# Own stage tables, straight counts and halved normalisation steps in a fused image, attention and expert kernel

### Which function is being tuned?

```python
h = p @ W_embed + b_embed + sin_positional_encoding(N, HIDDEN)[None]
for i in range(3):
    hw = h @ W_gcn[i]
    agg = hw * snorm
    agg = agg.at[:, dst].add(hw[:, src] * enorm)
    h = jax.nn.relu(agg + b_gcn[i])
h = h @ W_out + b_out
...
h = jnp.concatenate([h, txt], axis=1)
h = h + attn_ref(layernorm(h), ...)     # softmax over tokens of k, A = k^T q, v A, Wout, layernorm
h = h + ffn_ref(layernorm(h), ...)      # top-2 of 16 experts, h + moe, layernorm
```

### Which lines change?

Six edits are made together. (1) The first stages, the last ones and the rest get tables of their own; before, one set served all. The pixel copies of the second pair go from the first stage to the second. (2) The counts of near edges are made without a branch, as the one-hots come; the branch for far edges follows behind them. (3) The addition of the last shift (`f_beta`, POOL) goes from the attention table to the table of the expert network's end. (4) The second expert matmul works on two pieces of 204 columns for four of 102. (5) The long steps of normalisation, copies and graph work are divided in two halves, each with a slot of its own (index + 10 is the second half). (6) The position table is loaded for 64 partitions in place of 128, from the ACT queue, and that queue's first image loads wait for the two constants; the biases of the experts have a semaphore of their own.

```diff
 ATTENTION = (
-    ("ln_sum", "dve", 0, 0), ("ln_sub", "dve", 0, 0), ("ln_square", "act", 0, 5), ("ln_var", "dve", 0, 0),
...
+    ("ln_sum", "dve", 0, 0), ("ln_sum", "dve", 10, 0), ("ln_sub", "dve", 0, 0), ("ln_sub", "dve", 10, 0),
+    ("ln_square", "act", 0, 0), ("ln_square", "act", 10, 0), ("ln_var", "dve", 0, 0), ("ln_var", "dve", 10, 0),
...
+FIRST_PIXELS = (
+    (("pixels", "act", 0, 65), ("pixels", "act", 1, 66), ("pixels", "act", 2, 68), ("pixels", "act", 3, 68),
+     ("pixels", "act", 4, 71), ("pixels", "act", 5, 72), ("pixels", "act", 6, 73), ("pixels", "act", 7, 77),),
...
+FIRST_ATTENTION = (
+    ("ln_sum", "dve", 0, 0), ("ln_sum", "dve", 10, 5), ("ln_sub", "dve", 0, 9), ("ln_sub", "dve", 10, 12),
+    ("ln_square", "act", 0, 5), ("ln_square", "act", 10, 5), ("ln_var", "dve", 0, 20),
...
@@ run
+                    if ffn == 0:
+                        put(FIRST_ATTENTION, front_step, n + STEPS, 0, 0)
                     if front is not None:
-                        put(ATTENTION, front_step, n, front, par)
+                        put(FIRST_ATTENTION if setup is not None else LAST_ATTENTION if ending else ATTENTION,
+                            front_step, n, front, par)
+                    if setup == 1:
+                        put(FIRST_PIXELS[0], front_step, n + STEPS, ahead, par)
...
@@ tensor
-            pe.wait_ge(s_far, 1)
-            far_pe = pe.value_load(far[0:1, 0:1], min_val=0, max_val=1)
...
+            for j in range(EC):
+                if j == EC // 2:
+                    spread_roots()
+                pe.wait_ge(s_src, j + 1)
+                for t in range(NB - 1):
+                    m = count(near_count(t), t, j, *window(t), first=t % 3 == 0)
+            m.then_inc(s_cnt, NB - 1)
...
+            pe.wait_ge(s_fold, 2)
+            embed(0, 0)
+            embed(0, 1)
+
+            pe.wait_ge(s_far, 1)
+            far_pe = pe.value_load(far[0:1, 0:1], min_val=0, max_val=1)
             with pe.If(far_pe):
...
@@ ffn_step
-                for c in range(4):
+                for c in range(2):
+                    r = slice(2 * TOK * c, 2 * TOK * (c + 1))
                     for e in range(2):
-                        m = mm(O[D * e:D * (e + 1), turn % 2, TOK * c:TOK * (c + 1)], w2s[:, 2 * ep + e, :],
-                               hid[:, (n - 1 + e) % 4, TOK * c:TOK * (c + 1)], start=True, stop=True)
+                        m = mm(O[D * e:D * (e + 1), turn % 2, r], w2s[:, 2 * ep + e, :], hid[:, (n - 1 + e) % 4, r],
+                               start=True, stop=True)
...
@@ scalar
+            act.dma_start(pos[:], c_pos).then_inc(s_wemb, 16)
+            act.wait_ge(s_const, 32)
             for part in range(5, 12):
                 load_image_part(act, 0, part)
...
-                    act.activation(sq[:], xc[:], ACT.Square).then_inc(sems["squared"], 1)
+                    m = act.activation(sq[:, NC * part:NC * (part + 1)], xc[:, NC * part:NC * (part + 1)], ACT.Square)
+                    if part:
+                        m.then_inc(sems["squared"], 1)
```

More of the change, by code:

```diff
@@ L52 @@
 REACH = GRID
+PART = 10
 EPS = 1e-5
@@ new lines @@
+    ("aggregate", "pe", 0, 6), ("graph_relu", "act", 0, 8), ("graph_relu", "act", 10, 10),
+    ("node_mix", "pe", 1, 13), ("node_copy", "act", 1, 18), ("node_copy", "act", 11, 18),
+    ("aggregate", "pe", 1, 25), ("graph_relu", "act", 1, 29), ("graph_relu", "act", 11, 33),
+    ("node_mix", "pe", 2, 31), ("node_copy", "act", 2, 33), ("node_copy", "act", 12, 40),
+    ("aggregate", "pe", 2, 44), ("graph_relu", "act", 2, 45), ("graph_relu", "act", 12, 55),
+    ("tokens", "pe", 0, 56), ("tokens_copy", "dve", 0, 58), ("tokens_copy", "dve", 10, 62),
@@ new lines @@
+FIRST_PIXELS = (
+    (("pixels", "act", 0, 65), ("pixels", "act", 1, 66), ("pixels", "act", 2, 68), ("pixels", "act", 3, 68),
+     ("pixels", "act", 4, 71), ("pixels", "act", 5, 72), ("pixels", "act", 6, 73), ("pixels", "act", 7, 77),),
+    (("pixels", "act", 0, 54), ("pixels", "act", 1, 57), ("pixels", "act", 2, 58), ("pixels", "act", 3, 58),
+     ("pixels", "act", 4, 58), ("pixels", "act", 5, 63), ("pixels", "act", 6, 63), ("pixels", "act", 7, 63),),
+)
+FIRST_GRAPH = (
+    (("node_copy", "dve", 0, 18), ("node_copy", "dve", 10, 30), ("aggregate", "pe", 0, 26),
+     ("graph_relu", "act", 0, 11), ("graph_relu", "act", 10, 36), ("node_mix", "pe", 1, 38),
+     ("node_copy", "act", 1, 47), ("node_copy", "act", 11, 53), ("aggregate", "pe", 1, 49),
+     ("graph_relu", "act", 1, 58), ("graph_relu", "act", 11, 58), ("node_mix", "pe", 2, 58),
+     ("node_copy", "act", 2, 62), ("node_copy", "act", 12, 63), ("aggregate", "pe", 2, 60),
+     ("graph_relu", "act", 2, 63), ("graph_relu", "act", 12, 63), ("tokens", "pe", 0, 63),
+     ("tokens_copy", "dve", 0, 63), ("tokens_copy", "dve", 10, 63),),
+    (("embed", "pe", 0, 0), ("embed", "pe", 1, 6), ("node_copy", "dve", 0, 34), ("node_copy", "dve", 10, 34),
+     ("aggregate", "pe", 0, 42), ("graph_relu", "act", 0, 26), ("graph_relu", "act", 10, 26),
+     ("node_mix", "pe", 1, 42), ("node_copy", "act", 1, 46), ("node_copy", "act", 11, 54),
+     ("aggregate", "pe", 1, 55), ("graph_relu", "act", 1, 61), ("graph_relu", "act", 11, 62),
+     ("node_mix", "pe", 2, 63), ("node_copy", "act", 2, 62), ("node_copy", "act", 12, 62),
+     ("aggregate", "pe", 2, 63), ("graph_relu", "act", 2, 62), ("graph_relu", "act", 12, 63),
+     ("tokens", "pe", 0, 63), ("tokens_copy", "dve", 0, 63), ("tokens_copy", "dve", 10, 63),),
+)
@@ new lines @@
+LAST_GRAPH = (
+    ("embed", "pe", 0, 4), ("embed", "pe", 1, 8), ("node_copy", "dve", 0, 4), ("node_copy", "dve", 10, 8),
+    ("aggregate", "pe", 0, 14), ("graph_relu", "act", 0, 18), ("graph_relu", "act", 10, 21),
+    ("node_mix", "pe", 1, 36), ("node_copy", "act", 1, 38), ("node_copy", "act", 11, 38),
+    ("aggregate", "pe", 1, 36), ("graph_relu", "act", 1, 41), ("graph_relu", "act", 11, 41),
+    ("node_mix", "pe", 2, 44), ("node_copy", "act", 2, 46), ("node_copy", "act", 12, 49),
+    ("aggregate", "pe", 2, 56), ("graph_relu", "act", 2, 58), ("graph_relu", "act", 12, 58),
+    ("tokens", "pe", 0, 60), ("tokens_copy", "dve", 0, 60), ("tokens_copy", "dve", 10, 60),
+)
@@ new lines @@
+LAST_ATTENTION = (
+    ("ln_sum", "dve", 0, -3), ("ln_sum", "dve", 10, 0), ("ln_sub", "dve", 0, 0), ("ln_sub", "dve", 10, 0),
+    ("ln_square", "act", 0, 3), ("ln_square", "act", 10, 3), ("ln_var", "dve", 0, 0), ("ln_var", "dve", 10, 0),
+    ("ln_rstd", "pool", 0, -1), ("ln_apply", "dve", 0, 3), ("ln_apply", "dve", 10, 4), ("x1_turn", "pe", 0, 8),
+    ("x1_copy", "act", 0, 9), ("x1_copy", "act", 10, 10), ("keys", "pe", 0, 10), ("keys_max", "dve", 0, 8),
+    ("keys_exp", "act", 0, 13), ("keys_turn", "pe", 0, 13), ("keys_copy", "dve", 0, 11),
+    ("keys_copy", "dve", 10, 11), ("kx", "pe", 0, 16), ("kx_copy", "dve", 0, 16), ("kq", "pe", 0, 17),
+    ("kq_mask", "dve", 0, 16), ("vkq", "pe", 0, 18), ("vkq_copy", "dve", 0, 16), ("heads", "pe", 0, 18),
+    ("heads_copy", "dve", 0, 18), ("heads_copy", "act", 1, 18), ("heads_turn", "pe", 0, 18),
+    ("heads_turned", "act", 0, 19), ("heads_turned", "act", 10, 19), ("attn_out", "pe", 0, 19),
+    ("attn_bias", "dve", 0, 20), ("attn_bias", "dve", 10, 20), ("ln_square", "act", 1, 21),
+    ("ln_square", "act", 11, 21), ("ln_var", "dve", 1, 22), ("ln_var", "dve", 11, 22),
+    ("ln_rstd", "pool", 1, 21), ("res_gamma", "dve", 0, 24), ("res_gamma", "dve", 10, 24),
+    ("ln_apply", "dve", 1, 27), ("ln_apply", "dve", 11, 28), ("res_beta", "dve", 0, 30),
+    ("res_beta", "dve", 10, 32), ("ln_sum", "dve", 2, 33), ("ln_sum", "dve", 12, 33), ("ln_sub", "dve", 2, 33),
+    ("ln_sub", "dve", 12, 33), ("ln_square", "act", 2, 38), ("ln_square", "act", 12, 38),
+    ("ln_var", "dve", 2, 35), ("ln_var", "dve", 12, 35), ("ln_rstd", "pool", 2, 36), ("ln_apply", "dve", 2, 39),
+    ("ln_apply", "dve", 12, 41), ("x2_hi", "dve", 0, 42), ("x2_hi", "dve", 10, 42), ("x2_lo", "dve", 0, 42),
[3 rows of a table added]
+    ("gates_turn", "pe", 0, 56), ("gates_copy", "act", 0, 57), ("hbeta", "pool", 0, 18),
+)
@@ new lines @@
+LAST_FINAL_0 = (
+    ("f_beta", "pool", 0, 16), ("fold", "pe", 0, 21), ("f_add", "dve", 0, 21), ("fold", "pe", 1, 36),
+    ("f_add", "dve", 1, 35), ("fold", "pe", 2, 51), ("f_add", "dve", 2, 51), ("f_square", "act", 0, 53),
+    ("f_var", "dve", 0, 52), ("f_rstd", "pool", 0, 51), ("f_gamma", "dve", 0, 54), ("f_apply", "dve", 0, 56),
+    ("f_residual", "dve", 0, 56),
+)
+LAST_FINAL_1 = (
+    ("fold", "pe", 3, 4), ("f_add", "dve", 3, 3), ("f_square", "act", 1, 7), ("f_var", "dve", 1, 6),
+    ("f_rstd", "pool", 1, 6), ("f_gamma", "dve", 1, 12), ("f_apply", "dve", 1, 12),
+    ("f_residual", "dve", 1, 20),
+)
@@ L535, in _ @@
             for t in range(NB):
-                m = mm(O[0:TB, t // 4, 128 * (t % 4):128 * (t % 4 + 1)], pos[:, TB * t:TB * (t + 1)], wg[:, 0, :],
-                       start=True, stop=True)
```

(98 more changed lines are left out.)

119 lines of the change are left out of this document (71 added, 48 removed), and 16 rows, old and new, of tables (ATTENTION, FIRST_ATTENTION, LAST_ATTENTION, WEIGHTS).

### What does the profiler show before the change?

One profiled execution on the slowest core, in us unless ns is written; L12 is line 12 of the kernel. 1 busy time (PEld: TensorE's weight loads), 2 busy tenths in 40 slices (PEclk: granted clock), 3 DMA queues, 4 the chain that ended last, 5 costly groups with the idle time before them and its releaser, 6 DMA issues.

```text
span 873.5 us, 21657 instructions
## 1 busy us (share of the span) xinstructions
PE 734.3 (84%) x8818; PEld 596.5 (68%) x8818; DVE 571.2 (65%) x905; ACT 456.0 (52%) x794; POOL 411.6 (47%) x312
## 2 busy tenths in 40 slices
PE   2398674799999989998899699999999878967894
PEld 1397564687778767877688577877778656755683
DVE  3605436737785779566965578577957895678544
ACT  0133432556655567554855475556655654535572
POOL 1100212335664565556554745455645655465565
PEclk9788795899999999998999899999999998979997
DMA  6644352477338763776178634774322233231640
GB/s 81 84 77 90 36 56 20 111 113 111 93 94 110 96 128 85 122 102 140 35 142 96 102 93 117 97 114 118 93 81 79 69 89 92 68 88 37 173 144 22
DMA packets 65683, 80.75 MB, mean 92 GB/s; under 512 B 26130, under 2 KB 49066, under 8 KB 65578
## 3 DMA queue, kind: packets, MB, share of 16 engines
q1 hardware_dynamic: 62562, 76.69, 46.4%
q10 hardware_dynamic: 3016, 2.57, 1.9%
HBM read 75.06 MB, written 4.18 MB: 91 GB/s over the span
## 4 chain that ended last, share of the span: by engine, by line
PE 46%; DVE 22%; issue 10%; DMA 7%; POOL 7%; ACT 6%; SPq 0%; ACTq 0%; POOLq 0%; DVEq 0%
PE expert_ps L741 12%; PE expert_ps L770 11%; PE front L515 4%; POOL st L1275 4%; DVE shared L1224 4%; DVE shared L1103 3%; PE front L638 3%; DMA xt<-in_x 3%; DMA shared<-gates_d 3%; ACT px L814 2%; PE expert_ps L783 2%; POOL shared L1294 2%; PE front L671 2%; PE front L683 2%; PE front L659 2%
## 5 line engine op out<-in xcount | busy, mean ns | idle before, releaser
L1294 POOL TENSOR_TENSOR shared<-shared 128x408 f32<-128x408 f32 x224 | 263.3, 1176 | 246.9 <-DVE shared L1224 237.1
L889 ACT ACTIVATE shared<-expert_ps,b1s 128x408 f32<-128x408 f32 x512 | 286.2, 599 | 150.8 <-PE expert_ps L741 147.3
L741 PE MATMUL expert_ps<-shared 128*64 128x408 f16 x2048 | 246.2, 348 | 17.5 <-issue 9.1
L770 PEld LDWEIGHTS expert_ps<-shared,w2s 128*64 128x64 f32 x4096 | 213.1, 141 | 36.7 <-DVE shared L1224 13.6
L770 PE MATMUL expert_ps<-shared,w2s 128*64 128x102 f32 x4096 | 232.5, 257 | 6.4 <-DVE shared L1224 4.8
L1224 DVE SCALAR_TENSOR_TENSOR shared<-expert_ps,b2p,shared 128x408 f32<-128x408 f32 x256 | 160.1, 637 | 89.2 <-PE expert_ps L770 49.6
L741 PEld LDWEIGHTS expert_ps<-shared 128*64 128x64 f16 x2048 | 93.7, 110 | 76.9 <-ACT shared L889 37.7
L1275 POOL TENSOR_TENSOR st<-st,mhalf 102x16 f32<-102x16 f32 x24 | 77.1, 3212 | 102.1 <-DVE st L1060 102.1
L638 PE MATMUL front<-adj,shared 112*128 112x168 f32 (+2 forms) x384 | 59.1, 311 | 17.5 <-ACT shared L841 15.6
L638 PEld LDWEIGHTS front<-adj,shared 112*128 112x128 f32 x384 | 55.4, 202 | 24.1 <-issue 23.3
L1103 DVE TENSOR_TENSOR shared<-shared,st 102x1024 f32<-102x1024 f32 x24 | 51.3, 2136 | 19.9 <-POOL st L1275 19.9
(11 more groups left out here) (186 smaller groups left out, 842.6 us busy)
## 6 DMA issues: line engine op xcount, KB each, us to landing
shared<-gates_d SPq DMA_DIRECT2D x256, 204.0 KB, 4.2
xt<-in_x SPq DMA_DIRECT2D x47, 196.0 KB
xt<-in_x SPq DMA_DIRECT2D x36, 192.5 KB
out<-alone SPq DMA_DIRECT2D x16, 204.0 KB
xt<-in_x ACTq DMA_DIRECT2D x12, 192.5 KB
gates_d<-shared SPq DMA_DIRECT2D x8, 102.0 KB, 2.3
shared<-in_L_ffn_w SPq DMA_DIRECT2D x1, 512.0 KB
w2s<-in_L_ffn_w SPq DMA_DIRECT2D x1, 512.0 KB
```

The lines of the kernel that those rows point to most:

```text
L741: m = mm(Z[r, n % 2, 0:GROUP], w1s[:, part, e, r], x2T[:, par, g // 2, GROUP * (g % 2):GROUP * (g % 2 + 1)], start=(part == 0), stop=(part ...
L770: m = mm(O[D * e:D * (e + 1), turn % 2, TOK * c:TOK * (c + 1)], w2s[:, 2 * ep + e, :], hid[:, (n - 1 + e) % 4, TOK * c:TOK * (c + 1)], sta ...
L889: act.activation(hid[:, n % 4, :], Z[:, n % 2, 0:GROUP], ACT.Relu, bias=b1s[:, n % EXPERTS:n % EXPERTS + 1]).then_inc(sems["hidden"], 1)
L1294: tt(acc[:, g % 2], acc[:, g % 2], tmp[:, (7 * g + ep) % TMPS], ALU.add).then_inc(sems["added"], 1)
```

### What were the times without the change?

| | before |
|---|---|
| time, median of 3 runs | 872.72 us (871.06 to 875.77) |
| profiled execution, own time | 875.29 us |
| profiled execution, span | 873.5 us |
| mean granted TensorE clock | 0.936 |
| PE busy | 734.3 us (84%) |
| PE weight loads busy | 596.5 us (68%) |
| DVE busy | 571.2 us (65%) |
| ACT busy | 456.0 us (52%) |
| POOL busy | 411.6 us (47%) |

### Did it help?

Change in run time: +7.1%.

The changed kernel takes 934.79 us (median of 4 runs, 931.64 to 938.71) against 872.97 us for the kernel before: 1.0708 times as long, 95% interval 1.0657 to 1.0759. It is 62 us slower.

What follows compares the result with a forecast made beforehand. TensorE was taken to bound the kernel from the second pair on, a chain of waits the roughly 157 us before. Gains of 7 + 6 + 4 + 10 + 3 = 30 us gave 843 us, between 820 and 868.

Steps and rivals of the forecast that it cites:

- The steady stages: Stretches from the second pair on: halves let VectorE's expert steps in between, winning a quarter of TensorE's idle time, some 10 us.
- The other side, 890 us: New slots make TensorE wait behind half-finished normalisations, 3 us in each of eight stretches, early gain lost; slower, chance 0.10.
- The early stages: Before the second pair: gains of 7 us (identity load), 6 us (edge counts) and 4 us (pixel copies).
- The first two terms: Setup and first edge count: identity load in 5 to 7 us gains about 7 us; counts without branch about 6 us.
- The third term: First pair's work: four of eight pixel copies come after the first normalisation squares, about 4 us, perhaps more.
- The 204-column pieces: Second expert matmul: larger pieces move the same columns, given 3 us in all.

### Why was the prediction wrong?

The prediction was 843 us, by 30 us of gains; measured were 934.79 us, 62 us more than before. A stage is the time from one pair's first expert ReLU to the next pair's. By the prediction's terms:

**The steady stages: a gain of 10 us was forecast, a loss of 80.2 us measured, over the six stages in which experts, attention and graph run side by side (105.5 us each for 92.1 us). This is the step that failed.** It held that dividing the long steps lets VectorE's expert steps in between, and so took a quarter of TensorE's idle time as won; the new slots themselves stood in the sum at nothing. That a step has halves says nothing of where they stand. Before, the squares of the first normalisation stood at slot 5, its root at slot 1 and its application at slot 4. The new slots put all of it (sums, centring, squares, variance, root and the first half of the application, on VectorE, ScalarE and GpSimd) into slot 0, with nothing between them. Engines work in order, so each waited there with its expert work behind it.

The main cause is thus the slots of the steady stages, not the halves: with these slots back as before, and halves, pieces and the moved addition kept, the kernel took 871.37 us, the time of before, and five of the six stages took 93.2 us each for 106.1 us. TensorE then was idle 7.7 us a stage, for 6.7 us before, so the halves won nothing of the quarter even there. Within the slots the head of the stage weighs most. With the graph and pixel slots of before the kernel took 925.79 us; with the head of the attention table put back as well (squares, root, application, the turning (transposition) of the normalised tokens x1 on TensorE and its copies, keys, and one GpSimd addition, `hbeta`) it took 893.06 us.

How it looks in the changed kernel, in the timeline of the head of a stage (start us, us, engine, line; in brackets the idle time and what ended it). L846 and L876 are the two expert matmuls, L1000 the ReLU between them, L1366 VectorE's expert step, L922 a pixel copy; of the normalisation L1170 centres, L960 squares, L1178 sums the squares and L1235 applies:

```profile
356.14 0.86 PE L846 MATMUL expert_ps<-shared 128*64 128x408 f16 x8
359.53 0.54 PE L846 MATMUL expert_ps<-shared 128*64 128x408 f16 x4 [2.53 <-ACT shared L1000]
...
373.02 0.91 PE L876 MATMUL expert_ps<-shared,w2s 128*64 128x204 f32 x8 [2.37 <-DVE shared L1366]
...
359.31 3.39 DVE L1170 TENSOR_TENSOR shared<-hL,st 102x512 f32<-102x512 f32 x2
363.93 1.28 DVE L1178 TENSOR_REDUCE st<-shared 102x8 f32<-102x512 f32 x2 [1.22 <-ACT shared L960]
...
368.44 2.83 DVE L1235 TENSOR_TENSOR shared<-shared,st 102x512 f32<-102x512 f32 x1 [3.02 <-POOL st L1417]
371.19 0.63 DVE L1366 SCALAR_TENSOR_TENSOR shared<-expert_ps,b2p,shared 128x408 f32<-128x408 f32 x1
...
355.12 3.85 ACT L922 COPY px<-xt 96x448 f32<-96x448 f32 x5
358.88 0.59 ACT L1000 ACTIVATE shared<-expert_ps,b1s 128x408 f32<-128x408 f32 x1
362.74 1.15 ACT L960 ACTIVATE shared<-shared 102x512 f32<-102x512 f32 x2 [3.27 <-DVE shared L1170]
```

VectorE waits 1.22 us for the squares and 3.02 us for the root, and the next expert step (L1366) comes only at 371.19 us; TensorE waits 2.37 us for it. The first half of the application also takes 2.83 us, for 0.67 us of the second half: the addition `hbeta`, which the new table puts right behind the root on GpSimd, runs beside it (368.37 us, 2.35 us). The last pixel copies, six of them in slot 63, come first on ScalarE, and TensorE waits 2.53 us for the ReLU behind them. The same head in the kernel before, TensorE and ScalarE (L515 is the embedding, L741 an expert matmul, L851 squares):

```profile
345.56 6.37 PE L515 MATMUL front<-wemb,px 96*112 96x128 f32 x56
351.86 0.54 PE L741 MATMUL expert_ps<-shared 128*64 128x408 f16 x4
...
347.65 1.06 ACT L851 ACTIVATE shared<-shared 102x1024 f32<-102x1024 f32 x1 [1.93 <-DVE shared L1054]
```

There the embedding keeps TensorE busy for 6.37 us while ScalarE waits and squares, and an expert matmul follows it without a wait. So in the changed kernel the graph and pixel tables and the attention table lose the same time at the head of the stage: putting back the attention slots alone left 930.19 us, the graph and pixel slots alone 925.79 us, and all of them together 884.75 us. Further on the third normalisation is as tight. TensorE (L813 turns its result, x2), then the busy time of three stretches around it (start and end us, length, then PE, PEld, DVE, ACT, POOL, granted clock, DMA share, GB/s):

```profile
433.20 0.51 PE L846 MATMUL expert_ps<-shared 128*64 128x408 f16 x4
437.84 1.54 PE L813 MATMUL front<-ident,shared 102*128 102x102 f16 x16 [4.12 <-DVE shared L1291]
...
445.49 1.57 PE L876 MATMUL expert_ps<-shared,w2s 128*64 128x204 f32 x8
...
447.60 0.85 PE L876 MATMUL expert_ps<-shared,w2s 128*64 128x204 f32 x8
```

```profile
433.00:438.00 5.00, 0.88 (x13) 0.40 (x8) 4.97 (x7) 0.92 (x2) 2.88 (x3) 0.87 0.73 184
438.00:444.00 6.00, 5.01 (x46) 4.12 (x46) 2.72 (x6) 2.18 (x3) 1.04 (x1) 0.50 0.01 3
444.00:449.00 5.00, 5.00 (x42) 3.09 (x38) 3.51 (x9) 2.74 (x5) 1.05 (x1) 0.70 0.27 85
```

Turning x2 (slot 46) stands two slots behind the subtraction that it needs (L1291, slot 44; before, slots 44 and 40), and TensorE waits 4.12 us. Such a wait can be paid twice: after it the granted clock is 0.50 of 2.4 GHz, that is 1.2 GHz, in the 6 us from 438 us on, and expert matmuls then take 1.57 us for 0.85 us. The Trainium skill says so too (TensorE: Matmul & The Clock Gate, "What's actually happening"): the array's clock is throttled unless recent activity releases it. This trace agrees, with 0.50 after the wait and a mean of 0.70 in the stretch in which it came back. Not every wait cost this: through the head of the stage shown above, with its waits of 2.53 and 2.37 us, the granted clock was 1.00. Over the six stages its mean was 0.92 for 0.98, and TensorE was busy 4.7 us longer in each; with the old slots back, and the same halves and pieces, it was 85.4 us a stage at 0.98 for 90.2 us.

**The other side, 890 us, had the right mechanism.** It said that the new slots would make TensorE wait in order behind half-finished normalisations, 3 us in each of eight stages. Measured were 13.4 us in each of six. Its other condition, that the early gain is lost in the image loads, came true only in part: 10.3 us stayed. It got a chance of 0.10, as if the places of the old table had been of little account. The rows of before already said otherwise: in one steady stretch TensorE was busy 83.75 of 90 us though every step of the same chain lay in that stretch, so the old slots were hiding most of it, and new slots had more to lose there than to win.

**The early stages: 17 us were forecast (7 from an identity load that comes sooner, 6 from edge counts without a branch in front of them, 4 from pixel copies put behind the first squares), 10.3 us measured at the first expert ReLU.** The first two terms were too small at their place. The load took 3.7 us for 13.09 us, less than the forecast's 5 to 7 us, for which it named no row. The first matmul came 9.4 us earlier and the first count 19 us. But the gain was cut behind them, by the pixels' load (3.88 us of wait), an embedding at a granted clock of 0.65 (9.67 us for 6.31 us) and 2.51 us where the branch now stands, so that the first graph step came 12.0 us earlier. The third term did not come: from there to the first squares it took 29.6 us for 28.4 us. Working out a chain's gain at its head gives a bound, not the gain at its end. The 10.3 us are of one execution each; in the six kernels of the experiments, whose early stages are the same, the first expert ReLU came at 146.9 to 154.2 us (150.1 in the changed kernel, 160.4 before).

**The 204-column pieces: 3 us forecast.** In the last stage, where experts run alone, six expert units of two steps took 8.29 us (892.78 to 901.07 us) where they took 8.36 us before (816.79 to 825.15 us). Over 256 units that would be 3 us, an estimate from these two stretches; it fits the size, but the pieces were not put back by themselves.

The last two stages, which also got tables of their own, gained 6.6 us that no term had; those tables were not tested by themselves.

What stays open: the last of the six stages has a table of its own for its graph steps and loses as well (102.6 us for 89.4 us; 104.7 us with the other slots back), and that table was not put back by itself. Within the head of the stage, squares, root, application, turning, copies, keys and the addition `hbeta` were put back together, so their single shares were not measured; that the squares matter most is read from the timeline only.

### What carries over to other kernels?

When engines run fixed lists, a step's price is not its duration but what stands behind it while it waits. Put a producer and its consumer on another engine some slots apart, and put work that needs neither (here an embedding of 6.4 us) into the time between. Judge a new table of slots by the idle time in front of TensorE at the head of one stage, and look whether the clock falls behind a wait there, which makes it cost again. Dividing steps won nothing by itself here: TensorE was idle 7.7 us a stage with the halves at the old slots, for 6.7 us with whole steps. Two tables that stall the same stretch must be tested together, since putting back one alone showed 5 to 9 us of 62 us.

### What did the runs show of the hardware?

In these traces an addition on GpSimd from two SBUF tensors does not slow certain VectorE steps beside it, it holds them until it ends. First the changed kernel with the graph and pixel slots of before, then that with the head of the attention table put back as well, VectorE and GpSimd:

```profile
362.87 2.23 DVE L1192 TENSOR_SCALAR st<-st 102x16 f32<-102x16 f32 x1
365.14 1.29 DVE L1194 TENSOR_TENSOR shared<-hL,st 102x512 f32<-102x512 f32 x2
...
362.73 2.34 POOL L1462 TENSOR_TENSOR shared<-shared,bf_b 102x1024 f32<-102x1024 f32 x1
```

```profile
347.41 3.40 DVE L1194 TENSOR_TENSOR shared<-hL,st 102x512 f32<-102x512 f32 x2
...
347.31 2.35 POOL L1446 TENSOR_TENSOR shared<-hL,ba_b 102x1024 f32<-102x1024 f32 x1
```

A multiplication of 16 elements per partition (L1192) takes 2.23 us and ends at 365.10 us, just after the addition (362.73 + 2.34 = 365.07 us); elsewhere the like takes 0.17 us. The two centring halves (L1194) take 1.29 us with GpSimd idle and 3.40 us beside an addition of 2.35 us. The Trainium skill (GPSIMD Engine Reference, "1. Specifications") says that GpSimd shares its SBUF interfaces with VectorE, with contention for instructions with two SBUF inputs or in a 2-port mode; the trace agrees for the centring and gives its size; whether the multiplication, with one tensor input, ran in such a mode no row shows. Yet the time did not follow. With the addition (`f_beta`) moved from slot 0 to slot 35 of the changed kernel its centring halves took 1.29 us too, and the first twelve slots of a stage 23.9 us for 25.3 us. But slots 12 to 44 took 46.5 us for 44.6 us: the addition (2.79 us) now stood beside the centring of the third normalisation, whose halves took 4.31 us for 2.16 us in one stage. The kernel took 934.31 us for 934.79 us.
